# A four-layer graph network on one core: the gated weight products moved ahead of the load loop, and the last normalisation interleaved with the gated layer's outputs

## What was changed

Four edits, in the order of the kernel:

1. The gated weights are loaded before the adjacency. The first 8 of 12 products run ahead of the load loop, two products to a PSUM bank through four banks, so that VectorE takes 512 columns at once; the other 4 follow tile 0 and the bias products tile 2.
2. In tiles 1, 3 and 5 ScalarE keeps both halves of the turned columns.
3. For head 0 VectorE marks tiles 0 and 1 (not 2 and 3), and does so before it makes the head's low parts.
4. The last normalisation runs by groups of four tiles (`NodeStream`) among the gated layer's outputs; the Q, K, V weights are loaded and split there too. The output bias is added to `x` at the start of the gated layer, so that an output tile takes one VectorE operation in place of two. The next block begins with the projections.

```diff
 # NodeValues: small=None lets the caller place the small tiles (left out)
 # load_and_attention_layer
+    FIRST_TILES = (0, 1, 8, 9, 13)
+
+    def dve_tiles(n):
+        return DVE_TILES if n else FIRST_TILES
...
-    PRODUCTS_AT = range(1, 6)
+    PRODUCTS_AT = (0, 2)
+    BOTH_ON_ACT = (1, 3, 5)
     TURNS_AT = {2: 0, 3: 1, 4: 2, 6: 3}
...
+    def on_act(t, half):
+        return half == 0 or t in BOTH_ON_ACT
...
+            weights.sync(sp)
             for t in range(NT):
-                if t == STAGES:
-                    weights.sync(sp)
                 if t >= STAGES:
                     sp.wait_ge(rows_cast, t - STAGES + 1)
...
             pe.wait_ge(ident_made, 1)
+            pe.wait_ge(w_made, 3)
             products = weights.tensor(pe)
+            next(products)
             for t in range(NT):
                 turn(t)
-                if t == 0:
-                    pe.wait_ge(w_made, 3)
                 if t in PRODUCTS_AT:
                     next(products, None)
...
             products = weights.vector(dve)
+            next(products)
             for t in range(NT):
-                keep_columns(t)
+                if not on_act(t, 1):
+                    keep_columns(t)
...
             make_f(0)
+            mark(0, 0)
             parts(0)
             dve.sem_inc(evacuated, BANKS)
-            dve.wait_ge(et_spread, 1)
             for n in range(H):
-                mark(n, 1)
+                if n:
+                    mark(n, 1)
                 keep_edges(n, 0)
                 keep_edges(n, 1)
...
 # GatedWeights.tensor
-        for m in range(2):
-            for k in range(FT):
-                for g in range(3):
-                    if n >= 2:
-                        pe.wait_ge(self.m_kept, n - 1)
-                    for o in range(FT):
-                        mm = nc.tensor.matmul(c.psum[:, 4 + n % 2, 0:D], self.io[:, m, o, k * P:(k + 1) * P],
-                                              self.wg[:, FT * m + o, g * D:(g + 1) * D], start=(o == 0), stop=(o == FT - 1))
-                    mm.then_inc(self.m_made, 1)
-                    n += 1
+        for n in range(12):
+            m, k, g = n // 6, n // 3 % FT, n % 3
+            if n == 8:
                 yield
-
-        pe.wait_ge(self.m_kept, 12)
+            if n >= 8 and n % 2 == 0:
+                pe.wait_ge(self.m_kept, n // 2 - 3)
+            for o in range(FT):
+                mm = nc.tensor.matmul(c.psum[:, 4 + n // 2 % 4, D * (n % 2):D * (n % 2 + 1)], self.io[:, m, o, k * P:(k + 1) * P],
+                                      self.wg[:, FT * m + o, g * D:(g + 1) * D], start=(o == 0), stop=(o == FT - 1))
+            if n % 2:
+                mm.then_inc(self.m_made, 1)
+        yield
+        pe.wait_ge(self.m_kept, 6)
...
 # GatedWeights.vector
+        for n in range(6):
+            if n == 4:
                 yield
+            dve.wait_ge(self.m_made, n + 1)
+            nc.vector.tensor_copy(self.raw[:, 2 * D * n:2 * D * (n + 1)], c.psum[:, 4 + n % 4, :]).then_inc(self.m_kept, 1)
+        yield
...
 # gated_layer
+    final = S.final = NodeStream(c, "n3", F, small=F + 60 * KB)
+    qkv = S.qkv = Split(c, "w4", w32, S.w_hi, S.w_lo)
...
+        sp.wait_ge(gate_done, GT * NC * STEPS)
+        for m, name in enumerate(("L3_WQT", "L3_WKT", "L3_WVT")):
+            sp.dma_start(w32[:, m * FT * D:(m + 1) * FT * D].rearrange("p (t f) -> p t f", f=D),
+                         dram[name].rearrange("(t p) f -> p t f", p=P)).then_inc(w_loaded, 16)
...
         output(0)
         output(1)
-        output(2)
         hidden(3, 0)
         hidden(3, 1)
+        output(2)
+        pe.wait_ge(t_made, FT * NC)
+        pe.wait_ge(gate_read, 3 + GT * NC * STEPS)
+        final.turns(pe, 0)
+        final.turns(pe, 1)
         output(3)
+        final.turns(pe, 2)
+        final.turns(pe, 3)
...
-                nc.vector.scalar_tensor_tensor(y[:, t % 2, :], c.psum[:, 2 + t % 2, 0:D], osplit.unscale, o2_bias,
-                                               ALU.mult, ALU.add).then_inc(y_made, 1)
-                dve.wait_ge(y_made, t + 1)
-                nc.vector.tensor_tensor(x[:, t, :], y[:, t % 2, :], x[:, t, :], ALU.add).then_inc(x_made, 1)
+                dve.wait_ge(biased, t + 1)
+                nc.vector.scalar_tensor_tensor(x[:, t, :], c.psum[:, 2 + t % 2, 0:D], osplit.unscale, x[:, t, :],
+                                               ALU.mult, ALU.add).then_inc(x_made, 1)
 
         dve.sem_inc(st_low, 1)
         low_parts(0, 0)
+        for t in range(NT):
+            nc.vector.tensor_tensor(x[:, t, :], x[:, t, :], o2_bias, ALU.add).then_inc(biased, 1)
...
         output(0)
         hidden_low(2)
+        final.stats(dve, 0, x_made)
         output(1)
+        final.lows(dve, 0)
+        next(parts)
+        final.stats(dve, 1, x_made)
         output(2)
+        final.lows(dve, 1)
         hidden_low(3)
+        final.keeps(dve, 0, 1)
+        next(parts)
+        final.stats(dve, 2, x_made)
+        final.keeps(dve, 1, 1)
         output(3)
+        final.lows(dve, 2)
+        final.stats(dve, 3, x_made)
+        final.lows(dve, 3)
+        final.keeps(dve, 2, 1)
+        for _ in parts:
+            pass
+        final.keeps(dve, 3, 1)
...
 # gated_layer, scalar
         hidden_high(2)
+        final.deviation(act, 0)
+        final.highs(act, 0)
         hidden(3, 0)
         hidden(3, 1)
         hidden_high(3)
+        final.deviation(act, 1)
+        final.highs(act, 1)
+        final.keeps(act, 0, 0)
+        qkv.scalar(act)
...
 # hard_attention_layer
-            nodes.tensor(pe)
-            split.ready(pe)
-            nodes.ready(pe)
             for n in range(4 * NC):
...
-            nodes.vector(dve, prepare())
-
+            dve.wait_ge(w_loaded, 16)
             link(nc.vector.tensor_scalar(k_bias, w32[:, 3 * FT * D:3 * FT * D + 1], split.scale, STATE_SCALE * DOWN,
                                          ALU.mult, ALU.mult))
```

More of the change, by code:

```diff
@@ L137, with __init__ @@
 class NodeValues:
-    def __init__(self, c, name, tmp, sp_at=AT_SP):
+    def __init__(self, c, name, tmp, sp_at=AT_SP, small=None):
         self.c, self.nc = c, c.nc
@@ L146, in __init__ @@
         self.centred = c.view(tmp, [NT, D], F32)
-        small = tmp + 16 * KB
+        small = tmp + 16 * KB if small is None else small
         self.stats_of = c.view(small, [NT, 6], F32)
@@ L484, in load_and_attention_layer, with act_tiles @@
     DVE_TILES = (2, 3, 8, 9, 13)
-    ACT_TILES = tuple(j for j in range(NT) if j not in DVE_TILES)
+    FIRST_TILES = (0, 1, 8, 9, 13)
+    def dve_tiles(n):
+        return DVE_TILES if n else FIRST_TILES
+    def act_tiles(n):
+        return tuple(j for j in range(NT) if j not in dve_tiles(n))
+    ACT_TILES = act_tiles(1)
     STEEP = 2.0 ** 64
@@ L501, in banks_of, with kept_until @@
         return c.psum[:, 2 * half:2 * half + 2, :].rearrange("p b (k i) -> p (b k) i", i=P)
+    def on_act(t, half):
+        return half == 0 or t in BOTH_ON_ACT
+    def kept_until(t, half):
+        done = [on_act(*divmod(n, 2)) for n in range(2 * t + half + 1)]
+        return (cols_act, sum(done)) if done[-1] else (cols_dve, len(done) - sum(done))
     def columns(t, half):
@@ L525, in _ @@
                 sp.dma_start(stage[:, t % STAGES, :], adj[t]).then_inc(adj_loaded[t % STAGES], 16)
-            sp.wait_ge(weights.m_kept, 12)
+            sp.wait_ge(weights.m_kept, 6)
             sp.dma_start(S.raw_dram, weights.raw).then_inc(spilled, 16)
@@ L561, in turn @@
                 pe.wait_ge(rows_cast, t + 1)
-                for half, kept in enumerate((cols_act, cols_dve)):
+                for half in range(2):
                     if t:
-                        pe.wait_ge(kept, t)
+                        pe.wait_ge(*kept_until(t - 1, half))
                     for k in range(NT // 2):
@@ L613, in _ @@
                     features(n)
-            pe.wait_ge(cols_act, NT)
-            pe.wait_ge(cols_dve, NT)
+            pe.wait_ge(cols_act, NT + len(BOTH_ON_ACT))
+            pe.wait_ge(cols_dve, NT - len(BOTH_ON_ACT))
             pe.wait_ge(h_kept, NT)
@@ L770, in mark @@
                     dve.wait_ge(edge_free, PAIRS * (n - 1) + p + 1)
-                if p == DVE_TILES[0] // 2:
+                if p == dve_tiles(n)[0] // 2:
                     dve.wait_ge(s_spread[n % 2], 16 * (n // 2) + 16)
                 for j in (2 * p, 2 * p + 1):
-                    if j in DVE_TILES:
+                    if j in dve_tiles(n):
                         nc.vector.tensor_scalar(pairs[p][:, j % 2, :], s_rep[:, n % 2, :], small["neg_d"][:, j, n:n + 1],
@@ L778, in keep_edges @@
             def keep_edges(n, p):
[L780 to L783, removed]
+                own = [j in dve_tiles(n) for j in (2 * p, 2 * p + 1)]
+                if any(own):
+                    dve.wait_ge(marked_dve, tiles_until(dve_tiles(n), n, p))
+                if not all(own):
```

(109 more changed lines are left out.)

## The program it belongs to

```python
h = relu(ln(x)); x = x + L0(h, adj)   # graph attention, 8 heads
#   hW = h @ W.T + b;  e = leaky_relu(s_src[i] + s_dst[j]);  masked softmax over j;  elu(attn @ hW)
h = relu(ln(x)); x = x + L1(h, adj)   # relu([h @ W_self, (mask @ h / deg) @ W_nb] @ W_comb + b)
h = relu(ln(x)); x = x + L2(h, A)     # gated, 5 steps
#   for _ in range(5):
#     a_in = A @ (s @ in_W.T + in_b);  a_out = A.T @ (s @ out_W.T + out_b)
#     r, z = sigmoid([a_in, a_out, s] @ {r,z}_W.T + b);  h_hat = tanh([a_in, a_out, r*s] @ h_W.T + b)
#     s = (1 - z) * s + z * h_hat
#   out = tanh(s @ o1_W.T + o1_b) @ o2_W.T + o2_b
h = relu(ln(x)); x = x + L3(h, adj)   # Q, K, V; scores masked; only the best key of a row counts, / 8 heads
```

## The kernel as it stood

| | |
|---|---|
| time, median of 3 | 1942.29 us (1940.66 to 1943.22) |
| the profiled execution | 1939.32 us |
| its span | 1937.5 us |
| granted TensorE clock, mean share of full speed | 0.965 |
| TensorE busy | 1702.0 us (88%) |
| VectorE busy | 1137.3 us (59%) |
| ScalarE busy | 807.2 us (42%) |
| GpSimd busy | 643.6 us (33%) |

### Its profile

The page is one execution under the profiler, slowest core; times in us unless marked ns, Lnnn a source line. Parts: engine busy times, 40 slices in busy tenths (PEclk is TensorE's granted clock), DMA queues, the critical chain, the costliest instruction groups (busy, mean ns, idle before and its releaser), DMA issues. The chain is left out here.

```text
span 1937.5 us, 32801 instructions
## 1 busy us (share of the span) xinstructions
PE 1702.0 (88%) x13088; PEld 926.2 (48%) x13088; DVE 1137.3 (59%) x1911; ACT 807.2 (42%) x792; POOL 643.6 (33%) x388
## 2 busy tenths in 40 slices
PE   4899899698999999999999999999999486676665
PEld 3789895354444444444444444444444242333333
DVE  6789797567133423352333423351335769999998
ACT  4899892212111211121111211121113257888887
POOL 0000000000255925564555725590558001232321
PEclk9989999799999999999999999999999788999999
DMA  7611100110000100010001100100000045655555
GB/s 274 230 45 48 45 25 2 36 50 22 3 1 7 27 12 1 1 33 12 1 1 22 23 1 1 22 13 11 1 1 1 17 98 104 112 114 110 111 112 109
DMA packets 187029, 89.94 MB, mean 46 GB/s; under 512 B 173195, under 2 KB 181003, under 8 KB 183565
## 3 DMA queue, kind: packets, MB, share of 16 engines
q1 hardware_dynamic: 186900, 88.07, 18.6%
HBM read 36.06 MB, written 3.74 MB: 21 GB/s over the span
## 5 line engine op out<-in xcount | busy, mean ns | idle before, releaser
L1000 PE MATMUL psum<-arena 128*128 128x512 fp8e4 x2816 | 615.4, 380 | 8.1 <-DVE arena L1542 7.5
L1445 PE MATMUL psum<-arena 128*128 128x512 f16 x2160 | 469.9, 379 | 3.4 <-ACT arena L1667 3.4
L1000 PEld LDWEIGHTS psum<-arena 128*128 128x128 f16 x2816 | 275.8, 98 | 342.6 <-issue 14.2
L1643 POOL TENSOR_SCALAR arena<-arena,uv 128x512 f32<-128x512 f16 x120 | 214.6, 1789 | 460.4 <-DVE psum L1551 448.8
L1445 PEld LDWEIGHTS psum<-arena 128*128 128x128 f16 x2160 | 211.0, 98 | 259.2 <-issue 5.3
L2004 DVE CUSTOM_DVE_ANT_0 arena<-psum,arena 128x1024 f32<-128x1024 f32 x256 | 302.0, 1250 | 2.3 <-issue 2.2
L1542 DVE SCALAR_TENSOR_TENSOR arena<-psum,arena 128x512 f16<-128x512 f32 x80 | 55.2, 690 | 366.4 <-ACT arena L1658 366.4
L2090 ACT ACTIVATE arena<-arena 128x2048 fp8e4<-128x2048 f32 x128 | 249.1, 1993 | 45.3 <-DVE arena L2004 45.3
L1904 PE MATMUL psum<-arena 128*128 128x512 f16 x512 | 159.4, 395 | 103.3 <-DVE arena L2004 96.2
L1667 ACT ACTIVATE arena<-psum,arena,scales 128x512 f32<-128x512 f32 x120 | 92.9, 777 | 357.7 <-DVE psum L1551 357.7
L1551 DVE TENSOR_TENSOR psum<-psum,arena 128x512 f32<-128x512 f32 x120 | 83.1, 696 | 265.3 <-PE psum L1445 201.3
(11 more groups left out here) (196 smaller groups left out, 1541.2 us busy)
## 6 DMA issues: line engine op xcount, KB each, us to landing
arena<-in_adj_dram SPq DMA_DIRECT2D x16, 1024.0 KB, 5.2
arena<-s_rows_dram SPq DMA_DIRECT2D x8, 1024.0 KB, 4.8
arena<-arena SPq DMA_DIRECT2D x48, 128.0 KB, 2.3
arena<-arena SPq DMA_TRANSPOSE x192, 3.0
arena<-in_x_dram SPq DMA_DIRECT2D x4, 512.0 KB, 5.5
out_dram<-arena SPq DMA_DIRECT2D x16, 128.0 KB, 2.0
arena<-in_L_WgT_dram SPq DMA_DIRECT2D x1, 1536.0 KB, 16.4
raw_dram<-arena SPq DMA_DIRECT2D x1, 1536.0 KB, 10.7
```

What stands on the lines that cost most here:

```text
L1000: mm = nc.tensor.matmul(c.psum[:, bank, :], values[:, j, k * P:(k + 1) * P], moving[b // FT][:, j, chunk * CH:(chunk + 1) * CH], start=(j ...
L1445: mm = nc.tensor.matmul(bank, mp[b][:, k, g * P:(g + 1) * P], mov, start=(first and n == 1), stop=(last and n == total))
L1643: nc.gpsimd.tensor_scalar(share, deg_in[:, chunk], uv[:, g:g + 1], None, ALU.mult).then_inc(parts_made, 1)
```

## Measured

Slower: a run takes 1.1% more time than it did.

| | before | after |
|---|---|---|
| time, median | 1941.47 us (1940.03 to 1943.22, 4 runs) | 1961.45 us (1959.67 to 1963.28, 4 runs) |
| ratio | | 1.0107, 95% interval 1.0094 to 1.0119 |
| span of the profiled execution | 1937.5 us | 1959.8 us |
| granted TensorE clock, mean | 0.965 | 0.956 |
| VectorE, ScalarE busy | 1137.3, 807.2 us | 1130.8, 813.4 us |

What follows compares the result with a forecast made beforehand. Three stretches, each bound differently: the load by its lock-step loop, head 0's start by ScalarE's marks, the outputs by VectorE. Terms +5 - 2 - 5.5 = -2.5 us gave 1939.8 us, range 1932 to 1946.5.

Steps and rivals of the forecast that it cites:

- The load, forecast at +5 us: Load loop: weights and 8 of 12 products ahead of turn 0 were to make the load end 5 us later.
- turn 0 moves by 8 us: Start of the load loop: turn 0 was to move from 18.81 us to about 27.
- the giving back: Load loop: taking the earlier stops away was to give back only a part of the delay, with no separate size.
- the price of the bias products' stop: Load loop: the bias products, put at 6.52 us, were still to stop the loop, sixteen passes besides, at tiles 0 and 2.
- Head 0, forecast at -2 us: Start of the head loop: with VectorE marking tiles 0 and 1, it starts about 2 us sooner relative to the load.
- The claim that TensorE carries the gain through: Head loop: TensorE was to carry the start, about 2 us sooner relative to the load, through.
- The output stretch, forecast at -5.5 us: First output to the projections: VectorE bounds it, 47.5 us against 52.8 us, so 5.5 us less.
- the waits: Output stretch: waits for TensorE's two output banks and the added table loads cost 2 us, the barrier 2.5 again.
- The way to slower that was named: Load loses the full 8 us, output stretch with table loads gains only 2: 1946.5 us; slower overall had 0.22.

## Looking back

### Why the prediction was wrong

**The main cause.** The time rose by 20 us, most of it because the load got 14.3 us longer, and that came from where the gated layer's fp32 weight products stand. With only those products, their two banks and their weight transfer put back as they were, the kernel took 1948.02 us against 1961.45 us (ratio to the kernel before 1.0035 against 1.0107), and its load ended 13.1 us sooner. Most of it is one small group, the 48 passes of the bias products behind tile 2: moved alone to tile 5 they gave 9.3 us back (1952.30 us). At tile 2 ScalarE idled 8.93 us for the transposes queued behind them. The second part of the 20 us is the output stretch, 3.9 us longer instead of shorter.

**The load, forecast at +5 us, measured at +14.3 us.** The argument was that turn 0 moves by 8 us, that sixteen passes and the bias products still stop the loop at tiles 0 and 2, and that the stops taken away give a part back. Turn 0 moved by 9.7 us, close to it, and the giving back was about right too: turn 2 was 8.1 us late, and with the bias products at tile 5 the load ended at 101.81 us, 5.9 us later than before, near the forecast. The step that failed is the price of the bias products' stop. It was put at the 6.52 us that they took at tile 5, and their move from tile 5 to tile 2 at nothing; the move made the load 8.4 us longer and the kernel 9.3 us slower. Two things were missed. First, a stop costs what the other engines cannot fill, not its own length: at tile 5 the bias products ran beside a normalisation group and put off the next turn by 1.6 us, at tile 2 they put it off by 9.0 us, and from 44 to 52 us no other engine worked. Second, the 6.52 us were measured mostly at the upper clock. In the kernel before the granted clock was 0.89 from 28 to 60 us; after the change it was 0.50, the 1.2 GHz level, all the way from 44 to 76 us, and the same passes took 10.35 us. It fell from 1.00 to 0.50 at 38 us, while TensorE waited 6.35 us for a keep just before turn 2. The Trainium skill, "TensorE: Matmul & The Clock Gate", section "HAM oscillation — how this bites in real kernels", says that a TensorE which waits between bursts of work falls back to half clock; this trace agrees in that fall, and in the stretch from 52 to 76 us, bursts between waits at a clock of 0.50. Of the 8.4 us about 3 us go with the slower passes themselves, an estimate from the 10.35 us that they took at tile 2 and the 7.23 us at tile 5; no run held the clock alone fixed.

**The double keeps.** ScalarE keeping both halves in tiles 1, 3 and 5 looked like a rival cause. With VectorE keeping its half everywhere the kernel took 1959.81 us, so it is worth about 2 us, no more than the scatter of the runs (in the trace the load ended 1.4 us sooner).

**Head 0, forecast at -2 us.** VectorE's marks brought the first masked edges 2.5 us nearer to the end of the load, as forecast, but the first reduction of head 0's sums started 38.4 us behind it where it had started 38.6 us behind. The claim that TensorE carries the gain through was the wrong step. ScalarE still makes eleven marks for head 0 at 15.26 / 8 = 1.91 us each, starting 7.7 us behind the load as before, and VectorE waits for them from the second pair on; that these marks are what holds head 0 is read from the trace and was not tested. The head loop as a whole took 1.8 us longer and the way from there to the first output 1.6 us. From the end of the load to the first output the kernel before took 1416.4 us and the one with only the new end 1416.8 us; all six kernels with the new head 0 took 1418.8 to 1420.2 us, also with the weight products, the double keeps or the end put back (the changed kernel itself 1419.8 us, 3.4 more than before). The new marking of head 0 is the one edit that those six share, and it was never undone by itself. So some 2 to 4 us of the 20 have no shown cause, and this edit is the open suspect.

**The output stretch, forecast at -5.5 us, measured at +3.9 us in the trace, and +5.0 us in time when this edit was made alone.** VectorE was taken as the bound, and its work was summed to 43 us, 2 us for waits and 2.5 us for the barrier between the blocks (47.5 us, which is 5.3 us under 52.8, not 5.5). The work was less, 37.95 us. The step that failed is the waits: 2 us were allowed, 15.0 us came, and 3.44 us at the barrier. In the old order the sixteen output tiles came in two almost unbroken runs, and VectorE waited 1.5 us for them; interleaved, each of the first three groups of four begins with two tiles ready and two that TensorE makes after a pause, and VectorE waited 8.7 us for output tiles and 5.2 us for transposes. The transposes of the second group also waited 6.55 us for ScalarE, which has the weight split and the third group ahead of the copy that frees their bank; before the split it stood idle itself for 3.64 us until VectorE had the scales. So the stretch was no longer one engine's sum but hung on three engines in turn; this is read from the waits. Putting the last outputs ahead of those transposes made the stretch 3.0 us shorter in the trace, but the time stayed at 1960.99 us, within the scatter, so that order is not shown to be the cause in the time. The Trainium skill, "ScalarE: Activation LUTs", section "What ACT_TABLE_LOAD costs", gives about 2.66 us for each switch of function set, the load and a drain; here the load took 1.28 us and the next function started right behind it (1547.07 + 1.28, then 1548.36), so the measurement is half the figure. The two added loads cost little here: VectorE waited 0.2 us for a Sqrt.

**The way to slower that was named** had the load lose the full 8 us by which turn 0 moves and the output stretch gain only 2 us, 1946.5 us in all. The load was worse than that and for another reason, and the end had the other sign.

**What stays open.** The weight products and the end together explain 14.0 + 5.0 of 20.8 us by the ratios. Putting the old end back into the changed kernel gave only 1.4 us, with intervals that overlap, while adding the new end to the old kernel cost 5.0 us, so the two do not simply add. Part of this may be that loads with the same code differ between programs: they ended at 110.20, 110.06 and 111.64 us in three of them, and at 95.87 and 94.45 us in two others. The cause of the 2 to 4 us between the load and the outputs is open too.

### What to carry to other kernels

In a lock-step loop, price a block of foreign work by what the other engines have to do beside it at that place, and place it where they are busy with something long: here 48 passes cost 9.3 us less at tile 5 than at tile 2. Do not price TensorE work by a row from a stretch at full clock when the change puts waits before it: the same passes took 6.52 and 10.35 us. When a serial stage is interleaved with its producer, count the waits at each hand-over, since less work for the busiest engine can still make the stretch longer: VectorE had 4.5 us less to do here, and the stretch took 3.9 us more.

### What the hardware showed that was not expected

In the changed kernel the bias products ran 10.35 us without a gap in the rows at a granted clock of 0.50, and it did not rise behind them: it stayed at 0.50 to 76 us. In the kernel before the same 48 passes took 6.52 us. They began at 55.37 us at a clock of 1.00, and it fell to 0.50 shortly before 60 us, although TensorE had run them without a gap since; the turn behind them took 1.87 us, the one ahead of them 1.06 us. Two windows of the kernel before, columns as above, and that turn:

```profile
58.00:60.00 2.00, 2.00 (x18) 2.00 (x18) 1.86 (x7) 1.15 (x3) 0.00 (x0) 0.89 0.81 274
60.00:61.00 1.00, 1.00 (x6) 1.00 (x6) 1.00 (x3) 1.00 (x3) 0.00 (x0) 0.50 1.00 426
```

```profile
61.74 1.87 PE L567 MATMUL psum<-ident,arena 128*128 128x128 f16 x16
```

The changed kernel with the bias products at tile 5 shows the same: the clock was 1.00 from 62 to 64 us and 0.50 from 66 to 68 us, inside passes that ran from 61.00 to 68.23 us. What stood right before these two falls was work and not a wait; why the clock fell under work without a gap is not shown.
